# Attention of a vision-transformer layer: one copy per Gram product, keys copied later, score products ahead of the value projections

## The chip, the cores and the metric

The kernel runs on one core of one Trainium2 chip. The metric is the time of one execution on the device, in microseconds (us). A core has the matrix engine TensorE (PE in the profile, its weight loads PEld), VectorE (DVE), ScalarE (ACT), GpSimd (POOL) and SyncE (SP), which issues DMAs. Each engine works through its own list of instructions in order; semaphores tie the lists together.

## The reference

The whole is one layer: patch embedding, attention with landmarks and an iterated pseudo-inverse, and a mixture of experts. The change lies in the attention's first half.

```
h = patches(x) @ W.T + b;  h = concat([cls_tok, h])      # 16 images, 65 tokens of 192
qkv = layernorm(h) @ qkv_w + qkv_b                       # 12 heads of 16
S    = q @ k.T                                           # scores, 65 x 65 a head
expS = exp(max(S - rowmax(S), -88))
pinv = moore_penrose_iter_pinv(expS, 6)
prod = expS @ (pinv @ (expS @ [v, 1]))
ctx  = prod[..., :-1] / max(prod[..., -1:], 1e-8)
h = h + ctx @ proj_w + proj_b
h = h + moe(layernorm(h))                                # top 2 of 8 experts
```

With 65 tokens each landmark is a token of its own, so one matrix of exponentials X per head serves for all three uses. The kernel forms X.T X (65 columns, the Gram matrix) and X.T [v, 1] (17 columns) in one product, 82 columns a head, and works on Gram matrices from there.

## The kernel before, in words

Sixteen images are handled as eight pairs; `m` is the image in the pair. The order of each engine's work is written out by hand, in one function `attention(i, ...)` per engine, called for i = 0 to 7. For each pair the steps are these.

- `transpose_x` (PE), `transposed_x` (ACT): the normalised tokens `xn`, made by `normalise` (DVE, L940), are turned.
- `project_qk` (PE, into `duo`), `qk_out` (ACT, L693 and L696): queries and keys with their biases, two copies each. `spread_k` (POOL, L520) lays the keys out by blocks of heads, `kbd`, in two instructions of 520 and 260 columns.
- `project_v` (PE, into `bank2` or `bank3`, L1451 and L1452) and `values` (DVE, L1003).
- `scores(i, m)` (PE, L1517): 65x65 scores of 12 heads into the PSUM tile `sx[m]`, in 8 matmuls.
- `maximum(i, m)` (DVE): row maximum L962, difference L965, clamp at -88 L970. Then `exponential` (ACT, L702).
- `transposes(i, m)` (PE, L1525) back into `sx[m]`, and `transpose_out` (ACT, L721); `column_sums` (DVE, L1010).
- `products(i, m)` (PE, L1535): the Gram products into `sx[m]`, 6 heads to each half of the partitions, and `L1540` for the last row. `gram_out(i, m)` (ACT): for each half of the heads a copy of 65 columns a head to `gall` (L729, 64x390) and one of 17 columns to `wall` (L731, 64x102). `scores` of the next pair needs `sx[m]` free and so waits for all four copies.
- GpSimd, behind the key spread of pair 7: the projection's bias is added to all tokens (`hid`, L551 and L553). Behind the spreads of pairs 2, 3 and 4 it makes small constants and fills (L532 to L545).

`gall` is the second half of `big`, a buffer that holds expert weights otherwise; `wall` was a tile of its own. After the last pair VectorE takes maxima for the pseudo-inverse's scale (L1061 to L1075), and the Gram stage begins: `begin` (DVE, L1093) scales a pair of images out of `gall` (128x780), once for each of eight; the iteration then fills the time to about 345 us. `apply` (PE, L1678) multiplies by `wall`. Routing and the experts follow.

In pair 0 the embeddings of later pairs (`embed`, L1465) stand between the attention's steps, and the last of them releases a square root with its table loads on ScalarE (L669, L747) ahead of `gram_out(0, 0)`.

Of the kernel before, what the change touches and what calls it, by code (L numbers as in the profile page):

```python
# [23 lines left out]
B = 16  # L24
# [66 lines left out]
def build(nc, xp, cls_tok, tok_w, tok_b, qkv_w, qk_b, v_b, proj_w, proj_b, wg, bg, w1, b1, w2, b2, out):  # L91
    ctx = ExitStack()
    with ctx:
# [47 lines left out]
        big = sb("big", [128, B * H * N])  # L141
        gall = big[:, PAIRS * H * N:2 * PAIRS * H * N].rearrange("p (i h n) -> p i h n", i=PAIRS, h=H)
        wall = sb("wall", [128, PAIRS, H, VA])
# [145 lines left out]
        def sems(prefix, n):  # L289
# [20 lines left out]
        xt_done, xtv_ok, csum_ok, gram_done, g_ok, w_ok = (  # L310
            sem(n) for n in ("xt_done", "xtv_ok", "csum_ok", "gram_done", "g_ok", "w_ok"))
# [341 lines left out]
        def _(act):  # L653
# [33 lines left out]
            def qk_out(i, s):  # L687
                act.wait_ge(qk_done, i + 1)
                if not isinstance(i, int) or i > 1:
                    act.wait_ge(score_done, 2 * i - 2)  # L690
                    act.wait_ge(kbd_ok, 2 * i - 2)
                for f in range(2):
                    act.activation(qT[s][:, f].rearrange("p m n -> p (m n)"), bank[1][:, 130 * f:130 * f + 130],  # L693
                                   ACT.Identity, bias=qbs[:, f:f + 1], scale=DH ** -0.5).then_inc(q_ok, 1)
                for f, src in ((0, bank[1][:, 260:390]), (1, bank[0][:, 256:386])):
                    act.activation(kT[s][:, f].rearrange("p m n -> p (m n)"), src,  # L696
                                   ACT.Identity, bias=qkb[:, 2 + f:3 + f], scale=1.0).then_inc(k_ok, 1)
# [15 lines left out]
            def gram_out_half(m, t):  # L713
                heads = slice(HH * t, HH * t + HH)
                act.wait_ge(gram_done, 2 * (PAIRS - 1) + 1 + m * (t + 1))
                act.copy(gall[halves[m], PAIRS - 1, heads], gram[m][halves[t], :, 0:N]).then_inc(g_ok, 1)
                act.copy(wall[halves[m], PAIRS - 1, heads], gram[m][halves[t], :, N:XW]).then_inc(w_ok, 1)
# [5 lines left out]
            def gram_out(i, m):  # L723

                act.wait_ge(gram_done, 2 * i + m + 1)
                settled(act)
                for t in range(2):
                    heads = slice(HH * t, HH * t + HH)
                    act.copy(gall[halves[m], bass.ds(i, 1), heads].rearrange("p a h n -> p (a h) n"),  # L729
                             gram[m][halves[t], :, 0:N]).then_inc(g_ok, 1)  # L730
                    act.copy(wall[halves[m], bass.ds(i, 1), heads].rearrange("p a h v -> p (a h) v"),  # L731
                             gram[m][halves[t], :, N:XW]).then_inc(w_ok, 1)

            def attention(i, s, first, more):
# [5 lines left out]
                if more:  # L740
                    qk_out(i + 1, 1 - s)
                if not first:
                    gram_out(i - 1, 1)
                transpose_out(i, 0)
                if first:
                    deviation1(4)
                    act.activation(table[:, :], ident[:, 0:1], ACT.Exp)  # L747
# [9 lines left out]
            qk_out(0, 0)  # L757
# [126 lines left out]
        def _(dve):  # L884
# [179 lines left out]
            dve.wait_ge(w_ok, 2 * B)  # L1064
# [12 lines left out]
            dve.wait_ge(g_ok, 2 * B)  # L1077
# [370 lines left out]
        def _(pe):  # L1448
# [57 lines left out]
            def scores(i, s, m):  # L1506
# [5 lines left out]
                if not isinstance(i, int) or i:  # L1512
                    pe.wait_ge(g_ok, 4 * i + 2 * m - 2)
                    pe.wait_ge(w_ok, 4 * i + 2 * m - 2)
# [29 lines left out]
            def attention(i):  # L1544
# [3 lines left out]
                scores(i, s, 0)  # L1548
                if not more:
                    keep_warm(2, 1)  # L1550
# [15 lines left out]
                if more:  # L1566
                    project_v(i + 1, 0)
                if i == 0:
                    embed(7)
                scores(i, s, 1)  # L1570
                products(i, 0)
                if more:
                    project_v(i + 1, 1)
                if i < PAIRS - 2:
                    transpose_x(i + 2)
# [332 lines left out]
```

## Time and profile before

| | us |
|---|---|
| median of 3 timed runs | 498.45 (496.12, 498.55, 498.45) |
| the profiled execution, own time | 495.05 |
| its span | 493.3 |
| busy in it: PE | 449.1 (91%) |
| DVE | 335.9 (68%) |
| ACT | 279.0 (57%) |
| POOL | 252.3 (51%) |

Attention of pairs 1 to 7 lies between 37 and 113 us of the span. An engine's busy time says how full its list is; what sets the pace is seen in what each start waited for. In rows in order of time the columns are: start, duration, engine, line, operation, what it writes and reads with the shapes, and how many instructions the row merges; in square brackets the idle time of the engine before it and what ended that. Matrix products in fp32 appear as two records each.

### The profile page before, as it was taken

To read this page: it belongs to the slowest core of one execution; us is meant where nothing else is said; L and a number is where in the kernel's file an instruction comes from. 1 tells how busy PE (TensorE), PEld (TensorE's weight loads), DVE (VectorE), ACT (ScalarE), POOL (GpSimd) and SP (SyncE) were. 2 spreads that over 40 slices of the span, in tenths; PEclk is the share of its full clock that TensorE was granted. 3 is DMA by queue.
4 is the path that set the end of the run, shared out by engine and by line. 5 is a ranking of instruction groups with operands and counts; after the bars stand their busy time and mean duration, and the time that the engine had idled before them with its cause. 6 is when DMAs were issued, how large, how long until landed. Compare 5 with 4: busy or idle time off the path is not lost.

```text
span 493.3 us, 21339 instructions
## 1 busy us (share of the span) xinstructions
PE 449.1 (91%) x8723; PEld 363.2 (74%) x8723; DVE 335.9 (68%) x879; ACT 279.0 (57%) x1086; POOL 252.3 (51%) x563
## 2 busy tenths in 40 slices
PE   7998999998997899998999999998778999999991
PEld 6887777776865577676767677776467999999990
DVE  4468887897788878797897978896673433343321
ACT  1356677665686647785677756683204545544550
POOL 3111322305688737886578846884022645655642
PEclk9999999999999999998999999998579999999996
DMA  8429300001000000000000010210101223223322
GB/s 226 160 96 405 150 1 1 2 4 65 4 4 5 5 3 5 21 11 13 5 16 8 21 37 22 72 32 19 34 11 34 41 42 46 39 47 49 42 25 24
DMA packets 14768, 22.77 MB, mean 46 GB/s; under 512 B 4336, under 2 KB 11856, under 8 KB 14544
## 3 DMA queue, kind: packets, MB, share of 16 engines
q1 hardware_dynamic: 9296, 16.48, 10.0%
q0 software_dynamic: 4608, 4.72, 6.7%
q8 instruction: 70, 1.15, 0.9%
q10 hardware_dynamic: 768, 0.21, 0.2%
q14 instruction: 26, 0.21, 0.1%
HBM read 17.35 MB, written 4.06 MB: 43 GB/s over the span
## 4 chain that ended last, share of the span: by engine, by line
PE 37%; DMA 17%; POOL 14%; DVE 14%; issue 10%; ACT 7%; POOLq 0%; DVEq 0%; SPq 0%; ACTq 0%
DMA out<-area,idx_add 16%; POOL area L606 8%; PE sx L1644 7%; PE sx L1661 6%; PE sx L1651 5%; PE sx L1465 3%; POOL edge_s L586 3%; DVE front L965 3%; DVE rmax L962 2%; POOL dot_turn L588 2%; PE duo L1678 2%; PE bank L1621 2%; PE sx L1517 2%; ACT big L729 2%; DMA area<-xp 1%
## 5 line engine op out<-in xcount | busy, mean ns | idle before, releaser
L1644 PEld LDWEIGHTS sx<-area 64*64 64x64 f32 x4608 | 89.9, 135 | 28.0 <-DVE area L1122 6.5
L1644 PE MATMUL sx<-area 64*64 64x65 f32 x4608 | 93.0, 221 | 1.1 <-issue 0.5
L1661 PE MATMUL sx<-spare,outer_l 64*64 64x390 f32 x768 | 89.6, 507 | 0.0
L648 POOL DMA_INDIRECT out<-area,idx_add x24 | 40.4, 1682 | 50.2 <-DMA out<-area,idx_add 25.2
L606 POOL TENSOR_TENSOR area<-area,eye_stay 128x390 f32<-128x390 f32 x48 | 46.3, 975 | 2.0
L1122 DVE SCALAR_TENSOR_TENSOR area<-area,sx 128x780 f32<-128x780 f32 x48 | 45.9, 956 | 0.4
L633 POOL DMA_INDIRECT area<-x_rows,idx_get x24 | 24.7, 1031 | 34.6 <-DVE idx_get L1378 27.6
L867 ACT ACTIVATE area<-sx,area 128x128 f32<-128x128 f32 x144 | 39.7, 375 | 2.4 <-PE sx L1828 1.8
L588 POOL COPY dot_turn<-dot 128x1 f32<-128x1 f32 x144 | 29.2, 203 | 22.0 <-DVE dot L1143 15.4
L857 ACT COPY area<-duo 128x128 f32<-128x128 f32 x24 | 6.4, 265 | 59.3 <-PE duo L1816 59.3
L1621 PE MATMUL bank<-ident,col 64*64 64x64 f32 x384 | 30.5, 227 | 7.9 <-DVE col L1115 4.7
L1824 PE MATMUL sx<-area 128*128 128x128 f32 x288 | 36.2, 275 | 1.6 <-issue 0.8
L1824 PEld LDWEIGHTS sx<-area 128*128 128x128 f32 x288 | 35.2, 192 | 2.3 <-ACT area L859 1.2
L1661 PEld LDWEIGHTS sx<-spare,outer_l 64*64 64x64 f32 x768 | 30.3, 134 | 8.1 <-issue 1.1
L784 ACT ACTIVATE spare<-edge_y,head_of 128x65 f32<-128x65 f32 x112 | 31.5, 335 | 1.0 <-POOL edge_y L566 1.0
L784 ACT ACTIVATE spare<-edge_s,head_of 128x65 f32<-128x65 f32 x112 | 31.4, 335 | 0.0
L1135 DVE TENSOR_TENSOR spare<-edge_s,head_of 128x260 f32<-128x260 f32 (+1 forms) x48 | 28.8, 600 | 3.0 <-ACT edge_s L777 2.3
L1106 DVE TENSOR_TENSOR area<-sx,eye_gamma 128x780 f32<-128x780 f32 x32 | 30.6, 956 | 0.0
L777 ACT COPY edge_y<-bank 128x64 f32<-128x64 f32 x48 | 10.2, 212 | 34.7 <-PE bank L1621 34.1
L1621 PEld LDWEIGHTS bank<-ident,col 64*64 64x64 f32 x384 | 20.9, 134 | 11.4 <-DVE col L1115 6.7
L780 ACT ACTIVATE outer_l<-edge_y,tile_of 128x64 f32<-128x64 f32 x96 | 28.2, 341 | 1.5
L780 ACT ACTIVATE outer_l<-edge_s,tile_of 128x64 f32<-128x64 f32 x96 | 28.2, 340 | 1.5
(325 smaller groups left out, 1046.8 us busy)
## 6 DMA issues: line engine op xcount, KB each, us to landing
w2a<-w SPq DMA_DIRECT2D x1, 4608.0 KB, 14.5
area<-xp SPq DMA_DIRECT2D x8, 384.0 KB, 6.8
big<-w SPq DMA_DIRECT2D x1, 3072.0 KB, 21.9
big<-w SPq DMA_DIRECT2D x16, 96.0 KB, 2.9
front<-b SPq DMA_DIRECT2D x1, 768.0 KB, 4.1
x_rows<-front SPq DMA_DIRECT2D x16, 48.0 KB, 2.3
out<-hid SPq DMA_DIRECT2D x16, 48.0 KB, 2.0
tokw<-tok_w SPq DMA_DIRECT2D x1, 576.0 KB, 5.8
```

Of the source, the lines that this page charges most:

```text
L588: pool.tensor_copy(dst[to], dot[k][of, :]).then_inc(done, 1)
L606: pool.tensor_tensor(Yh[k][:, t], Y[k][:, t], shift[:, :].unsqueeze(1).broadcast_to([128, HH, N]), ALU.add).then_inc(yh_ok[k], 1)
L648: pool.indirect_dma_start(out=out, out_offset=bass.IndirectOffsetOnAxis(ap=idx_add[:, j:j + 1], axis=0), in_=yout[j % 2], in_offset=None, ...
L780: act.activation(outer_l[k][:, t, :], edge[:, 0:NPATCH], ACT.Copy, scale=tile_of[:, t:t + 1]).then_inc(sides_a_ok, 1)
L784: act.activation(outer_r[k][:, h, :], edge[:, :], ACT.Copy, scale=head_of[:, h:h + 1]).then_inc(sides_a_ok, 1)
L867: act.activation(hT[p][:, mt, :], HP[p][:, mt // HM, SLOTS * (mt % HM):SLOTS * (mt % HM) + SLOTS], ACT.Relu, bias=b1s[p][:, mt:mt + 1], sc ...
L1106: dve.tensor_tensor(S[k], P[k], eye_gamma[:, :].unsqueeze(1).unsqueeze(1).broadcast_to([128, 2, HH, N]), ALU.add).then_inc(x_ok[k], 1)
L1122: dve.scalar_tensor_tensor((F if last else Y)[k], old, KEEP, P[k], ALU.mult, ALU.add).then_inc(f_ok if last else x_ok[k], 1)
L1621: last = pe.matmul(edges[k][halves[u]], columns[k][halves[u]].rearrange("p t c -> p (t c)"), ident[halves[u], halves[u]], start=True, stop ...
L1644: pe.matmul(P[k][halves[t], u, h, :], src[halves[u], t, h, 0:NPATCH], src[halves[u], t, h, :], start=(h == 0), stop=False)
L1661: last = pe.matmul(P[k][halves[t], u].rearrange("p h n -> p (h n)"), outer_l[k][halves[u], t, :], outer_r[k][halves[u]].rearrange("p h n - ...
L1824: pe.matmul(HP[p][:, mt // HM, SLOTS * (mt % HM):SLOTS * (mt % HM) + SLOTS], w1s_h[p][:, SLOTS * mt:SLOTS * mt + SLOTS], xe_h, start=(mt % ...
```

## The change

Three edits. `gall` and `wall` become one buffer `gram_all` inside `big`, 82 columns a head, and each Gram half is copied by one instruction of 64x492 instead of two; one semaphore does for both. On ScalarE `qk_out` is cut in two: `q_out` stays, `k_out` moves behind `gram_out(i-1, 1)` and `transpose_out(i, 0)`. On TensorE `project_v(i+1, 0)` moves from ahead of `scores(i, 1)` to behind `products(i, 0)`, and the transposition of the next tokens from the end of a pair to behind the next pair's first scores.

```diff
-        big = sb("big", [128, B * H * N])
-        gall = big[:, PAIRS * H * N:2 * PAIRS * H * N].rearrange("p (i h n) -> p i h n", i=PAIRS, h=H)
-        wall = sb("wall", [128, PAIRS, H, VA])
+        big = sb("big", [128, E * HID + PAIRS * H * XW])
+        gram_all = big[:, E * HID:E * HID + PAIRS * H * XW].rearrange("p (i h x) -> p i h x", i=PAIRS, h=H)
+        gall, wall = gram_all[:, :, :, 0:N], gram_all[:, :, :, N:XW]
...
-            def qk_out(i, s):
+            def q_out(i, s):
                 act.wait_ge(qk_done, i + 1)
                 if not isinstance(i, int) or i > 1:
                     act.wait_ge(score_done, 2 * i - 2)
-                    act.wait_ge(kbd_ok, 2 * i - 2)
                 for f in range(2):
                     act.activation(qT[s][:, f].rearrange("p m n -> p (m n)"), bank[1][:, 130 * f:130 * f + 130],
                                    ACT.Identity, bias=qbs[:, f:f + 1], scale=DH ** -0.5).then_inc(q_ok, 1)
+
+            def k_out(i, s):
+                act.wait_ge(qk_done, i + 1)
+                if i > 1:
+                    act.wait_ge(kbd_ok, 2 * i - 2)
                 for f, src in ((0, bank[1][:, 260:390]), (1, bank[0][:, 256:386])):
...
-                    act.copy(gall[halves[m], bass.ds(i, 1), heads].rearrange("p a h n -> p (a h) n"),
-                             gram[m][halves[t], :, 0:N]).then_inc(g_ok, 1)
-                    act.copy(wall[halves[m], bass.ds(i, 1), heads].rearrange("p a h v -> p (a h) v"),
-                             gram[m][halves[t], :, N:XW]).then_inc(w_ok, 1)
+                    act.copy(gram_all[halves[m], i, heads], gram[m][halves[t]]).then_inc(g_ok, 1)
...
                 exponential(i, 0)
                 if more:
-                    qk_out(i + 1, 1 - s)
+                    q_out(i + 1, 1 - s)
                 if not first:
                     gram_out(i - 1, 1)
                 transpose_out(i, 0)
+                if more:
+                    k_out(i + 1, 1 - s)
...
                 scores(i, s, 0)
+                if i and more:
+                    transpose_x(i + 1)
...
                 transposes(i, 0)
                 if i == 0:
                     embed(6)
-                if more:
-                    project_v(i + 1, 0)
-                if i == 0:
                     embed(7)
                 scores(i, s, 1)
                 products(i, 0)
                 if more:
+                    project_v(i + 1, 0)
                     project_v(i + 1, 1)
-                if i < PAIRS - 2:
-                    transpose_x(i + 2)
```

On TensorE, around the second scores of pair 1, this stood before, from the transposes of image 0 (L1525) over the projection (L1451, L1452), the scores (L1517) and the Gram product to the first scores of pair 2:

```order
L1525 MATMUL sx<-ident,front 65x65 x12
L1451 MATMUL bank<-wqkv_h,xT_h 65x192
L1452 MATMUL bank<-wqkv_l,xT_l 65x192
L1517 MATMUL sx<-spare,front 65x260 x2
L1517 MATMUL sx<-spare,front 65x130 x2
L1535 MATMUL sx<-front 64x82 x12
L1540 MATMUL bank<-front 6x108 x2
L1451 MATMUL bank<-wqkv_h,xT_h 65x192
L1452 MATMUL bank<-wqkv_l,xT_l 65x192
L1483 MATMUL duo<-ident,xn 96x128
L1484 MATMUL duo<-ident,xn 96x128
L1517 MATMUL sx<-front 65x260 x2
```

and this stands there now:

```order
L1526 MATMUL sx<-ident,front 65x65 x12
L1518 MATMUL sx<-spare,front 65x260 x2
L1518 MATMUL sx<-spare,front 65x130 x2
L1536 MATMUL sx<-front 64x82 x12
L1541 MATMUL bank<-front 6x108 x2
L1453 MATMUL bank<-wqkv_h,xT_h 65x192
L1454 MATMUL bank<-wqkv_l,xT_l 65x192
L1453 MATMUL bank<-wqkv_h,xT_h 65x192
L1454 MATMUL bank<-wqkv_l,xT_l 65x192
L1518 MATMUL sx<-front 65x260 x2
L1518 MATMUL sx<-front 65x130 x2
L1485 MATMUL duo<-ident,xn 96x128
```

The second scores follow the transposes directly; both projections stand behind the Gram product, and the transposition of the tokens (L1485) stands behind the first scores of the next pair.

On ScalarE, from the exponential of image 0 of pair 1 to that of image 1, this stood before (`front<-duo` are the query and key copies, `front<-sx` the copy of the transposed scores):

```order
L702 ACTIVATE front<-front 65x780
L693 ACTIVATE front<-duo,qbs 128x130 x2
L696 ACTIVATE front<-duo,qkb 128x130 x2
L729 COPY big<-sx 64x390
L731 COPY wall<-sx 64x102
L729 COPY big<-sx 64x390
L731 COPY wall<-sx 64x102
L721 COPY front<-sx 65x12x65
L729 COPY big<-sx 64x390
```

and this stands there now:

```order
L706 ACTIVATE front<-front 65x780
L692 ACTIVATE front<-duo,qbs 128x130 x2
L732 COPY big<-sx 64x492 x2
L724 COPY front<-sx 65x12x65
L700 ACTIVATE front<-duo,qkb 128x130 x2
L732 COPY big<-sx 64x492 x2
L706 ACTIVATE front<-front 65x780
```

Each Gram product has two copies instead of four, and the key copies (L700) come behind the Gram copies of the pair before and the transposed scores.

## Rows read from the trace of the kernel before

**Rows 1.** Busy time of each engine, five periods of the attention loop.
```profile
core 0: us, PE busy (x) PEld busy (x) DVE busy (x) ACT busy (x) POOL busy (x), PEclk, DMA share, GB/s
44.26:95.10 50.84, 48.21 (x610) 38.21 (x611) 43.59 (x75) 36.31 (x91) 11.39 (x23) 1.00 0.19 77
```

**Rows 2.** TensorE in order of time, S1 of pair 4 to S1 of pair 5.
```profile
74.77 0.88 PE L1517 MATMUL sx<-front 64*65 64x260 f32 x8 [0.18 <-ACT wall L731]
75.58 1.08 PE L1535 MATMUL sx<-front 128*64 128x82 f32 x24
...
76.88 0.54 PE L1451 MATMUL bank<-wqkv_h,xT_h 96*65 96x192 f32 x2
...
78.11 0.88 PE L1517 MATMUL sx<-spare,front 64*65 64x260 f32 x8
79.19 0.92 PE L1525 MATMUL sx<-ident,front 65*65 65x65 f32 x12 [0.20 <-ACT front L702]
79.95 0.44 PE L1451 MATMUL duo<-xT_h,wqkv_h 96*128 96x130 f32 x2
...
81.88 1.08 PE L1535 MATMUL sx<-front 128*64 128x82 f32 x24
...
83.18 0.92 PE L1525 MATMUL sx<-ident,front 65*65 65x65 f32 x12
...
84.93 0.44 PE L1517 MATMUL sx<-spare,front 64*65 64x260 f32 x2 [0.18 <-ACT wall L731]
```

**Rows 3.** VectorE in order of time: maximum and clamp of pair 4, a normalisation.
```profile
75.68 0.97 DVE L962 TENSOR_REDUCE rmax<-sx 65x12 f32<-65x780 f32 x1 [1.09 <-PE sx L1517]
...
77.69 0.56 DVE L970 TENSOR_SCALAR front<-front 65x780 f32<-65x780 f32 x1
...
84.27 0.48 DVE L940 TENSOR_SCALAR xn<-hid,mv,rstd 128x192 f32<-128x192 f32 x1
```

**Rows 4.** TensorE before the loop: two value projections, a transposition, an embedding.
```profile
17.24 0.49 PE L1451 MATMUL bank<-wqkv_h,xT_h 96*65 96x192 f32 x2
...
18.54 0.27 PE L1483 MATMUL duo<-ident,xn 128*96 128x128 f32 x1
...
18.76 0.49 PE L1465 MATMUL sx<-tokw,area 128*128 128x192 f32 x2
```

**Rows 5.** ScalarE in order of time: key copies and transposed scores of one period.
```profile
82.89 0.61 ACT L696 ACTIVATE front<-duo,qkb 128x130 f32<-128x130 f32 x2
...
84.81 0.81 ACT L721 COPY front<-sx 65x780 f32<-65x780 f32 x1
```

**Rows 6.** Groups by line, ScalarE, 54.4 to 95 us: busy, mean ns of one.
```profile
L729 ACT COPY big<-sx 64x390 f32<-64x390 f32 x16 | 7.6, 478 | 5.3 <-PE sx L1535 5.0
...
L731 ACT COPY wall<-sx 64x102 f32<-64x102 f32 x16 | 3.8, 238 | 0.0
```

**Rows 7.** GpSimd in order of time: the two instructions of a key spread.
```profile
83.58 1.06 POOL L520 TENSOR_TENSOR front<-front,quad 128x520 f32<-128x520 f32 x1 [8.51 <-ACT front L696]
...
84.60 0.64 POOL L520 TENSOR_TENSOR front<-front,quad 128x260 f32<-128x260 f32 x1
```

**Rows 8.** All engines in order of time, start of the loop.
```profile
30.24 0.54 PE L1451 MATMUL bank<-wqkv_h,xT_h 96*65 96x192 f32 x2
...
30.94 2.12 PE L1465 MATMUL sx<-tokw,area 128*128 128x192 f32 x12
...
37.44 0.88 PE L1517 MATMUL sx<-spare,front 64*65 64x260 f32 x8 [0.74 <-ACT wall L731]
...
44.26 0.88 PE L1517 MATMUL sx<-spare,front 64*65 64x260 f32 x8 [0.44 <-ACT wall L731]
```

**Rows 9.** All engines in order of time, the end of the loop.
```profile
95.34 3.44 POOL L551 TENSOR_TENSOR hid<-hid,pb 128x1536 f32<-128x1536 f32 x1
...
98.02 1.19 DVE L970 TENSOR_SCALAR front<-front 65x780 f32<-65x780 f32 x1
```

**Rows 10.** Groups by line, GpSimd, 20 to 120 us: a constant.
```profile
L541 POOL TENSOR_SCALAR drop_s<-eye 128x64 f32<-128x64 f32 x1 | 0.4, 374 | 0.1
```

**Rows 11.** The Gram stage's first scaling: duration ns min/median/max, first and last start.
```profile
L1093 DVE TENSOR_SCALAR area<-big,cscale x8: 614/618/623, 116.3 to 285.5; 128x780 f32<-128x780 f32 x8
```

More of the change, by code:

```diff
@@ L309, in build @@
             sem(n) for n in ("score_done", "rmax_ok", "diff_ok", "clamp_ok", "exp_ok"))
-        xt_done, xtv_ok, csum_ok, gram_done, g_ok, w_ok = (
-            sem(n) for n in ("xt_done", "xtv_ok", "csum_ok", "gram_done", "g_ok", "w_ok"))
+        xt_done, xtv_ok, csum_ok, gram_done, g_ok = (
+            sem(n) for n in ("xt_done", "xtv_ok", "csum_ok", "gram_done", "g_ok"))
         gmax_ok, gmaxT_done, gscale_ok, gbc_done, cscale_ok = (
@@ L715, in gram_out_half @@
                 act.wait_ge(gram_done, 2 * (PAIRS - 1) + 1 + m * (t + 1))
-                act.copy(gall[halves[m], PAIRS - 1, heads], gram[m][halves[t], :, 0:N]).then_inc(g_ok, 1)
-                act.copy(wall[halves[m], PAIRS - 1, heads], gram[m][halves[t], :, N:XW]).then_inc(w_ok, 1)
+                act.copy(gram_all[halves[m], PAIRS - 1, heads], gram[m][halves[t]]).then_inc(g_ok, 1)
             def transpose_out(i, m):
@@ L756, in _ @@
             deviation1(2)
-            qk_out(0, 0)
+            q_out(0, 0)
+            k_out(0, 0)
             deviation1(3)
@@ L1063, in _ @@
             dve.tensor_reduce(mx3[:, 2:3], gdw[:, :, VA], AX.X, ALU.max).then_inc(gmax_ok, 1)
-            dve.wait_ge(w_ok, 2 * B)
+            dve.wait_ge(g_ok, 2 * B)
             dve.tensor_reduce(mx3[:, 1:2], wall[:, :, :, VA - 1], AX.XY, ALU.max).then_inc(gmax_ok, 1)
@@ L1076, in _ @@
             dve.wait_ge(cscale_ok, 1)
-            dve.wait_ge(g_ok, 2 * B)
             def begin_columns(g, k):
@@ L1513, in scores @@
                     pe.wait_ge(g_ok, 4 * i + 2 * m - 2)
-                    pe.wait_ge(w_ok, 4 * i + 2 * m - 2)
                 for f, cols in ((0, slice(0, 4 * N)), (1, slice(4 * N, 6 * N))):
```

## The prediction

> **What bounds the kernel now.** I read three views: the busy times by stretch, to see which engine is full in the part that the change touches; then the order in time of TensorE in one period of that part; then VectorE, ScalarE and GpSimd in the same period, for what each start waited for. S0 and S1 below are the score products of a pair's image 0 and image 1, P0 and P1 its Gram products.
>
> The change lives in the attention loop, and only there. From S1 of pair 1 to S1 of pair 6 five periods pass in 50.84 us, 10.17 us each, with TensorE recorded busy for 48.21 us of them, VectorE 43.59, ScalarE 36.31, at full clock [rows 1]. So no engine is free by much: VectorE needs about 8.7 us of a period, and the gain that any reordering can bring stops there.
>
> Two waits sit in a period. S1 of pair 5 starts at 84.93, though its predecessors on TensorE are done: it waits for the Gram copies of ScalarE [rows 2]. Those copies could not start when P1 ended (81.88 + 1.08 = 82.96), since the four bias copies of queries and keys stood ahead and ended at 82.89 + 0.61 = 83.50 [rows 2, 5]. The copies end just before the next ScalarE instruction at 84.81, and S1 starts 0.12 after that one's start [rows 5]. The second wait is S0 at 78.11, 1.23 after the projection's start at 76.88, though projection and transposition take 0.65 + 0.22 [rows 2, 4]; it too waits for Gram copies. All else in the period is TensorE running its list.
>
> **The change part by part.** *Joint copy.* A Gram copy of 390 columns takes 0.478 and its values, 102 columns, 0.238 [rows 6]: (478 - 238) / 288 = 0.833 ns per column, so one of 492 columns should take 0.478 + 102 x 0.833 ns = 0.563. Before, the two halves of a product took 1.27 in all (from 83.50 to the next instruction at 84.81 [rows 5], less a handover of 0.02 at each end). Two joint copies take 2 x 0.563 + 0.02 = 1.15 if the second waits for the first's end, as the second half does now, so 0.12 is saved each time. The Trainium skill, in "ScalarE: Activation LUTs", section What ACT_TABLE_LOAD costs, says that consecutive activations overlap by about 93 ns; by that the pair takes 1.06 and each period gains 0.09 more. The trace shows 0.833 per column as that page has it.
>
> *Keys behind the Gram copies.* The copies of P1 have only the query copies ahead now and can start right at P1's end, where they stood 0.5 behind it.
>
> *TensorE's order.* One value projection leaves the place ahead of S1, both stand behind P0, and the x transposition moves behind S0. A projection takes 0.65 (two from 17.24 to 18.54), a transposition 0.22 (18.54 to 18.76) [rows 4].
>
> The new period, from S1 = 0, each step by its distance in rows 2: P0 at 0.81 (released by the copy of the transposed scores, which starts 0.12 ahead of S1 and takes 0.81 [rows 5]); projections from 0.81 + 1.30 = 2.11 to 3.41; S0 at 3.41, since P0's copies are done at 0.81 + 1.08 + 0.04 + 1.15 = 3.08. The x transposition is at 4.22, and the next transposes at about 4.54 with 0.1 for the wait. Those also need image 1's exponential: VectorE ends the clamp at 3.48 after S1 [rows 3] and the transposes came 0.94 after that end (78.25 to 79.19 [rows 2, 3]), so 4.42: in time. Queries and keys 5.30, P1 7.23 (1.93 later), P1's end 8.31, copies 8.35 to 9.50, S1 at 9.64. TensorE itself would reach S1 at 7.23 + 1.30 + 0.76 = 9.29 plus a wait or two, 9.5. So S1 stays released by the Gram copies, at 9.64 by the rows; I take 9.7, as each of the waits along the list adds a few hundredths. That is 0.46 less a period, 2.3 over five.
>
> *Keys later: is anyone late?* The key copies now run behind the transposed scores' copy: -0.12 + 0.81 - 0.09 + 0.61 = 1.20. GpSimd starts 0.08 after (83.50 to 83.58 [rows 5, 7]) and takes 1.65 for its two instructions (83.58 to 84.60 + 0.64 = 85.24 [rows 7]), to 2.94. S0 wants the result at 3.41: covered by 0.4 to 0.5. If k copies slipped past that, each 0.1 would cost 0.1 a period.
>
> *Start of the loop.* Pair 0 has one value projection ahead of the last embedding, 30.24 to 30.94 [rows 8]: 0.70 off the way to the embedding's bias, the table load and the first Gram copies. With 0.12 from the copies S0 of pair 1 comes 0.82 earlier, near 36.6 instead of 37.44 [rows 8]. From there: transposes 1.13 later (37.73), queries and keys 0.76 (38.49), P1 1.93 (40.42), S1 1.08 + 0.04 + 1.15 + 0.14 later (42.83) instead of 44.26: 1.4 gained.
>
> *End of the loop: one shared resource.* The clamp takes 0.56 as a rule [rows 3], but 1.19 in pair 6, where it starts at 98.02 while GpSimd's long addition of the projection bias runs from 95.34 to 98.78 [rows 9]. It ended 0.43 after that addition: the clamp cannot move data while GpSimd's instruction runs. VectorE's normalisation shows the same: it started at 84.27 and ended at 84.75, 0.11 after GpSimd's first instruction of two ended (83.58 + 1.06 = 84.64) [rows 3, 7]. It got in between two queued GpSimd instructions. After the change GpSimd's key spread of pair 7 ends at S1 + 2.94 and the long addition is queued right behind it, while the clamp starts at S1 + 2.92. Both ask at the same moment. If VectorE gets in first, pair 6 loses its 0.63 stall, and the addition, now later, ends near S1 + 6.9 and holds up the following clamp (asked for near 6.4 to 6.5) by 0.36 or so: a net gain of 0.25. The normalisation's case speaks for this, so it is my case, though the margin is some hundredths. A smaller meeting of this kind, with GpSimd's six constants behind the spread in pair 2 (0.37 each [rows 10]), costs 0.1 beyond TensorE's slack.
>
> *Strided reads.* The Gram stage's first scaling reads rows of 65 at a distance of 82 now instead of 780 in a run. It takes 0.62 for 780 columns [rows 11] against 0.97 for other VectorE work of that size [rows 3]; so between 0 and 0.35 more, eight times, two of them surely on the path. I take 0: the count of rows is even and nothing else in it changes. What TensorE reads (17 columns of a head) stays contiguous.
>
> *Sum:* 1.4 + 2.3 + 0.25 - 0.1 = 3.9 us, against the profiled execution's own 495.05 (span 493.3 and 1.75 around it): 491.2. What lies behind the attention moves as a block, as its first step waits for all Gram rows. The median of the timed runs, 498.45, lies 3.4 above the profiled one and their spread is 2.4; with the same 3.9 off it becomes 494.5. About 0.5% (2.5 us) is what a measurement of this kernel can tell from no change.
>
> **The rivals.** *B, the long addition gets in first.* Then the clamp of pair 6 ends at 2.9 + 3.44 + 0.43 = 6.8 after S1 instead of 4.1 now, and the whole of 2.65 lies on the path (the exponential, transposes and P1 of this pair come behind it, and no projection fills TensorE). S1 of pair 7 is then 2.5 later instead of 0.25 earlier: the sum is 1.4 + 2.3 - 0.1 - 2.5 = 1.1, so 497.3. For it: a queued GpSimd instruction starts in the record 0.04 before its predecessor ends (84.60 against 84.64 [rows 7]), and that would be ahead of the clamp; and the clamp may ask 0.13 after its start only (0.56 less the 0.43). The Trainium skill, in "SBUF — State Buffer", section Who interferes with whom, has it that whichever of the two engines issues first takes the shared ports for the whole instruction; by recorded starts (2.90 against 2.92) that rule would give B here, 497.3.
>
> *C, TensorE has less slack than reckoned.* The list has few gaps; if the waits at P0, S0 and behind the moved transposition (its copy must pass ScalarE behind the exponential before queries and keys start at 5.3) cost 0.25 more, the period is 9.95: 1.1 instead of 2.3, total 2.7, 495.8.
>
> *E, GpSimd keeps the port through all that is queued.* This is the slower side. Place: the clamp of image 1, which now meets the end of every key spread, where before it lay 2.6 us behind (85.24 against 87.85, a period after the 77.69 in rows 3). Price: pair 6 +2.5 as in B; pair 2, six constants of 0.37, clamp held 2.1, 2.0 beyond slack; pairs 1 and 4, small fills behind the spread, 0.3 each (an estimate from rows 10). Total 1.4 + 2.3 - 2.5 - 2.0 - 0.6 = 1.4 slower, 499.9. It decides once the spread ends ahead of the clamp's request everywhere. Against it: the normalisation that got in between two queued instructions [rows 3, 7].
>
> *F, more.* Copies that overlap and no lost hundredths: a period of 9.5, total 4.9, 493.5. *G, strided reads at the slow rate:* up to 2.8 of the 3.9 given back, 497.3 with the same 1.1 as B.
>
> **How the numbers follow.** My case 0.50, B 0.22, C 0.12, F 0.06, G 0.04, E 0.06. Predicted 494.5. The case's own range is 492.5 to 496.3 (0.1 or 0.2 a period either way, and 1.2 of run spread); B and G reach 497.3, with some spread 498.4. Low end 492.0 for F. Faster by over 0.5%: my case, less the runs whose spread hides it, half of C and F: 0.57. Within 0.5%: B, G, half of C, part of my case: 0.35. Slower: part of E and spread, 0.08.
>
> **What would show it.** Right: joint copies near 0.56; S1 to S1 near 9.7 with the Gram copy as its releaser; S0 released by TensorE's own list and not by GpSimd; S1 of pair 1 near 42.8; clamp of pair 6 at 0.56 and the addition stretched or later. Wrong: a clamp of 3 to 4 us in pair 6 (B) or pair 2 (E); a period near 9.95 with S1 straight behind the transposes (C); the first scaling at 0.97 (G); S0 waiting for the key spread.

## The result, and the profile after

| | before | after |
|---|---|---|
| first timing, median of 4 runs, us | 497.38 (496.12 to 498.55) | 488.75 (486.63 to 491.25) |
| ratio after/before, 95% interval | | 0.9854 [0.9804, 0.9903] |
| profiled execution, own time | 495.05 | 486.63 |
| its span | 493.3 | 484.9 |
| mean granted clock in it | 0.960 | 0.968 |
| mean of more runs, us | 495.96 (83 runs, 491.57 to 501.47) | 490.89 (22 runs, 486.63 to 495.01) |
| their mean granted clock | 0.9607 | 0.9600 |

The changed kernel is faster: 8.6 us by the first four runs of each, 5.1 us (1.0%) by the means of more runs. The 83 are the runs of before made beside the experiments below; the 22 hold the first four runs of after, and without these its mean is 491.3 and the difference 4.6. Five of the 83, and one run of e2 below, lie over 1.5% above the fastest of their kernel and count as slow: the means include them, the ratios to before leave them out, and without them the mean of before is 495.68 and the difference 4.8. The predicted 494.5, with a low end of 492.0, was too high by each of these. The attention loop first, in the changed kernel's own profile. Busy time in the five periods from S1 of pair 1 to S1 of pair 6 (the columns of [rows 1]):

```profile
core 0: us, PE busy (x) PEld busy (x) DVE busy (x) ACT busy (x) POOL busy (x), PEclk, DMA share, GB/s
42.47:91.02 48.55, 47.80 (x611) 37.94 (x611) 44.28 (x77) 35.23 (x71) 11.70 (x22) 1.00 0.21 85
```

TensorE is busy for 47.80 of 48.55, where it was 48.21 of 50.84: 0.75 us of gaps are left of 2.63. In order of time, TensorE in the changed kernel, one period from S1 to S1:

```profile
71.63 0.88 PE L1518 MATMUL sx<-front 64*65 64x260 f32 x8
...
73.76 0.54 PE L1453 MATMUL bank<-wqkv_h,xT_h 96*65 96x192 f32 x2
...
75.21 0.88 PE L1518 MATMUL sx<-spare,front 64*65 64x260 f32 x8
...
76.28 0.87 PE L1526 MATMUL sx<-ident,front 65*65 65x65 f32 x12
...
78.94 1.08 PE L1536 MATMUL sx<-front 128*64 128x82 f32 x24
...
80.24 0.92 PE L1526 MATMUL sx<-ident,front 65*65 65x65 f32 x12
...
81.32 0.88 PE L1518 MATMUL sx<-spare,front 64*65 64x260 f32 x8 [0.16 <-ACT big L732]
```

The period is 81.32 - 71.63 = 9.69. S0 at 75.21 carries no bracket: it starts behind the projections by TensorE's own list. S1 at 81.32 waits 0.16 for the Gram copies. ScalarE's joint copies in the same period:

```profile
79.49 0.60 ACT L692 ACTIVATE front<-duo,qbs 128x130 f32<-128x130 f32 x2
80.12 1.15 ACT L732 COPY big<-sx 64x492 f32<-64x492 f32 x2
81.29 0.81 ACT L724 COPY front<-sx 65x780 f32<-65x780 f32 x1
```

Two copies in 1.15, as computed; they start at 80.12, 0.10 behind P1's end at 80.02, with only the query copies ahead of them. They end at 81.27 and S1 follows 0.05 later; the transposed scores' copy stands directly behind them.

Behind the attention, the first scaling of each group of the Gram stage is a mark that both profiles have (L1093 before, L1095 after). Of the kernel before, then of the changed one:

```profile
116.32 0.62 DVE L1093 TENSOR_SCALAR area<-big,cscale 128x780 f32<-128x780 f32 x1
...
167.32 0.61 DVE L1093 TENSOR_SCALAR area<-big,cscale 128x780 f32<-128x780 f32 x1
...
225.04 0.61 DVE L1093 TENSOR_SCALAR area<-big,cscale 128x780 f32<-128x780 f32 x1
...
282.24 0.61 DVE L1093 TENSOR_SCALAR area<-big,cscale 128x780 f32<-128x780 f32 x1
```

```profile
111.82 0.62 DVE L1095 TENSOR_SCALAR area<-big,cscale 128x780 f32<-128x780 f32 x1
...
162.57 0.61 DVE L1095 TENSOR_SCALAR area<-big,cscale 128x780 f32<-128x780 f32 x1
...
218.70 0.62 DVE L1095 TENSOR_SCALAR area<-big,cscale 128x780 f32<-128x780 f32 x1
...
274.01 0.61 DVE L1095 TENSOR_SCALAR area<-big,cscale 128x780 f32<-128x780 f32 x1
```

The lead is 4.50, 4.75, 6.34 and 8.23 us, and 8.4 at the end of the spans. The attention gave 4.5; 3.7 more came in a stage whose list of instructions is the same in both. The stretches where the lead grew, in the profile of before:

```profile
167.00:171.00 4.00, 2.42 (x70) 1.38 (x66) 3.71 (x10) 2.01 (x8) 3.37 (x12) 0.96 0.00 0
171.00:174.00 3.00, 3.00 (x53) 2.35 (x49) 1.38 (x7) 1.31 (x6) 0.75 (x4) 0.50 0.02 5
...
228.00:232.00 4.00, 3.83 (x73) 3.10 (x77) 2.62 (x9) 1.54 (x7) 1.72 (x7) 0.58 0.02 6
```

and of the changed kernel, at its own second passage between groups and over the whole from 12 us on:

```profile
217.00:221.00 4.00, 2.73 (x68) 1.83 (x68) 3.71 (x11) 2.06 (x9) 3.56 (x10) 1.00 0.04 8
...
12.00:320.00 308.00, 291.10 (x7225) 221.60 (x7227) 260.43 (x614) 206.78 (x776) 174.12 (x458) 1.00 0.14 47
```

At a passage TensorE is busy for 2.4 to 2.7 us of 4, as it waits for VectorE and GpSimd. In the profile of before the granted clock then stood at 0.50 (1.2 instead of 2.4 GHz) for three microseconds, and at the next passage at 0.58 over four; in that of after it stayed at 1.00 from 12 to 320 us. The two falls are worth what the lead grew across them, 1.6 and 1.9 us. Whether they belong to the kernel or to the execution is the first thing that the experiments had to settle.

### The profile page after: what moved, and what is told of

It is laid out like the page before. It is cut to its first block, busy times and chain, and to the rows that moved or that the text cites. A ratio compares the mean times of both kernels' runs of the same rounds, so it can differ in the third digit from the quotient of the medians.

```text
span 484.9 us, 21299 instructions
## 1 busy us (share of the span) xinstructions
PE 444.4 (92%) x8723; PEld 359.6 (74%) x8723; DVE 338.6 (70%) x879; ACT 277.5 (57%) x1054; POOL 252.2 (52%) x563
## 3 DMA queue, kind: packets, MB, share of 16 engines
q8 instruction: 70, 1.15, 1.0%
## 4 chain that ended last, share of the span: by engine, by line
PE 46%; POOL 14%; DMA 13%; DVE 12%; issue 8%; ACT 6%; POOLq 0%; DVEq 0%; SPq 0%; ACTq 0%
DMA out<-area,idx_add 11%; POOL area L606 8%; PE sx L1643 7%; PE sx L1660 6%; PE sx L1650 4%; PE sx L1467 3%; POOL edge_s L586 3%; PE sx L1823 3%; PE sx L1518 3%; POOL dot_turn L588 2%; PE duo L1838 2%; PE duo L1677 2%; PE sx L1827 2%; PE bank L1620 2%; ACT big L732 2%
## 5 line engine op out<-in xcount | busy, mean ns | idle before, releaser
L1643 PEld LDWEIGHTS sx<-area 64*64 64x64 f32 x4608 | 87.2, 134 | 27.6 <-DVE area L1124 6.5
L1643 PE MATMUL sx<-area 64*64 64x65 f32 x4608 | 90.4, 219 | 0.9 <-DVE area L1095 0.4
L1660 PE MATMUL sx<-spare,outer_l 64*64 64x390 f32 x768 | 87.2, 499 | 0.0
L648 POOL DMA_INDIRECT out<-area,idx_add x24 | 39.2, 1632 | 50.5 <-DVE area L1436 39.1
L1137 DVE TENSOR_TENSOR spare<-edge_s,head_of 128x260 f32<-128x260 f32 (+1 forms) x48 | 30.2, 629 | 1.7 <-ACT edge_s L780 0.9
L1137 DVE TENSOR_TENSOR spare<-edge_y,head_of 128x260 f32<-128x260 f32 (+1 forms) x48 | 26.3, 548 | 4.3 <-ACT edge_y L780 3.3
```

The source lines that it names most:

```text
L648: pool.indirect_dma_start(out=out, out_offset=bass.IndirectOffsetOnAxis(ap=idx_add[:, j:j + 1], axis=0), in_=yout[j % 2], in_offset=None, ...
L1137: dve.tensor_tensor(outer_r[k][:, skip:HH, :], edge[:, :].unsqueeze(1).broadcast_to([128, HH - skip, N]), head_of[:, skip:HH].unsqueeze(2) ...
L1643: pe.matmul(P[k][halves[t], u, h, :], src[halves[u], t, h, 0:NPATCH], src[halves[u], t, h, :], start=(h == 0), stop=False)
L1660: last = pe.matmul(P[k][halves[t], u].rearrange("p h n -> p (h n)"), outer_l[k][halves[u], t, :], outer_r[k][halves[u]].rearrange("p h n - ...
```

## The experiments

The experiments ran on three chips, each with its own runs of the kernel before beside them (29, 31 and 23), and a ratio is always to those. Theory L: the falls come by chance in either kernel, and the change is worth what the attention shows. Theory C: the passages of before always fall, and the changed kernel's don't. The text compares means, since the times scatter; "at 0.960" is the mean moved to one granted clock by the slope of before's 83 runs, 0.32 us less for each 0.001 of clock. The correlation of time and clock over them is -0.80, so the clock goes with about two thirds of the variance and not with all of it.

| run | n | median | mean | clock | at 0.960 | ratio to before, 95% |
|---|---|---|---|---|---|---|
| before, all | 83 | 496.01 | 495.96 | 0.9607 | 496.2 | |
| after, all | 22 | 491.25 | 490.89 | 0.9600 | 490.9 | |
| before_again | 12 | 496.84 | 496.32 | 0.9602 | 496.4 | 1.0022 [0.9990, 1.0055] |
| after_again | 12 | 492.43 | 492.01 | 0.9581 | 491.4 | 0.9911 [0.9877, 0.9946] |
| e3_before_warm | 12 | 496.05 | 496.09 | 0.9598 | 496.0 | 1.0004 [0.9976, 1.0032] |
| e4_after_warm | 6 | 488.39 | 488.16 | 0.9668 | 490.3 | 0.9841 [0.9792, 0.9891] |
| e1_joint | 10 | 494.20 | 493.65 | 0.9603 | 493.7 | 0.9967 [0.9931, 1.0003] |
| e2_order | 10 | 495.72 | 495.75 | 0.9579 | 495.1 | 1.0002 [0.9973, 1.0031] |
| e5_keys | 10 | 497.45 | 497.36 | 0.9559 | 496.1 | 1.0039 [1.0010, 1.0068] |
| e6_proj | 10 | 495.59 | 495.71 | 0.9606 | 495.9 | 0.9993 [0.9967, 1.0019] |
| e7_order_wait | 12 | 493.61 | 492.90 | 0.9618 | 493.5 | 0.9942 [0.9910, 0.9975] |
| e8_after_wait | 6 | 491.12 | 490.34 | 0.9603 | 490.4 | 0.9896 [0.9834, 0.9958] |
| e9_best | 12 | 489.82 | 490.02 | 0.9596 | 489.9 | 0.9884 [0.9846, 0.9921] |
| after_third | 6 | 489.86 | 490.00 | 0.9610 | 490.3 | 0.9897 [0.9846, 0.9947] |

The correction takes away too much where a kernel's own stall lowers the clock (e2, e5); there the plain mean counts.

### Both kernels again

> The kernel before, once more, for the granted clock beside each run's span. The profiled execution of before had two stretches of the Gram stage at a granted clock of 0.79 (168 to 176 us and 224 to 232 us), the profiled one of after had none there; between the first scalings of the two the lead grows from 4.5 to 8.2 us. Theory L (luck): the clock falls at the passages between groups in some executions and not in others, whatever the kernel, at 1.6 to 1.9 us each. Then the times of one kernel scatter with the granted clock, and the fastest executions of this one come near 491.5 us (495.05 less 3.5). Theory C (cause): the kernel before always has its two falls. Then no execution comes below 495.

> The changed kernel once more. Theory L: some executions of it have falls too, the slow ones of its runs (490 to 491 us) show a lower granted clock than the fast ones (486.6), and the fastest of both kernels differ by 4.5 to 5 us. Theory C: the falls do not occur, the clock is the same in all runs and the difference of the medians stays near 8.5 us.

The ratio of the repeat is 0.9911, not 0.9854: the first four runs of after lay at the low side of its own scatter. The fastest run of before over all three chips is 491.57, where theory L had 491.5 and theory C nothing below 495. Windows of after_again's profile, the same instructions as after:

```profile
8.00:12.00 4.00, 4.00 (x17) 4.00 (x15) 1.34 (x5) 0.00 (x0) 0.00 (x0) 0.57 1.14 253
12.00:216.00 204.00, 192.21 (x4138) 149.03 (x4141) 169.37 (x386) 135.29 (x451) 99.19 (x245) 1.00 0.16 58
...
220.00:224.00 4.00, 2.87 (x72) 2.26 (x72) 3.71 (x11) 1.93 (x9) 3.35 (x10) 0.90 0.01 2
224.00:228.00 4.00, 4.00 (x82) 3.00 (x78) 2.01 (x10) 1.79 (x9) 0.72 (x4) 0.68 0.02 4
```

Here the changed kernel falls as well, at its second passage, and once more at 8 to 12 us, ahead of everything that was changed. The early one is worth 1.4: the first scaling starts at 113.21 instead of 111.82. In before_again there was one fall at this stage instead of two, at another place:

```profile
204.00:208.00 4.00, 4.00 (x97) 3.01 (x98) 1.57 (x6) 1.14 (x5) 2.01 (x6) 0.57 0.02 4
```

That one came inside a group, behind a stretch with TensorE busy for 3.67 us of 4, and e6 has the same. So the place and the number differ between executions of one kernel. Theory C falls, L stands: most of the scatter of 10 us goes with the granted clock, and at equal clock the change is worth 496.2 - 490.9 = 5.3 us.

The attention can be taken free of this, from the first scores of pair 0, ahead of all that was changed, to the first scaling. Their start in before and in after:

```profile
20.80 0.88 PE L1517 MATMUL sx<-front 64*65 64x260 f32 x8
```

```profile
20.79 0.88 PE L1518 MATMUL sx<-front 64*65 64x260 f32 x8
```

From there the first scaling comes 95.5, 95.4 and 95.4 us later in before, before_again and e3, and 91.0 later in each of after, after_again, after_third and e4. So the attention's gain is 4.4 to 4.5 us, whichever two of these profiles are compared.

### Filling the passages

Six products of 128x128 whose result nobody reads, spread over five places at each of the three passages; in e3 on the kernel before, in e4 on the changed one. The first two of the five places:

```diff
+                        keep_warm(2, 1)
                         last_edge(g - 1, 1)
+                        keep_warm(1, 1)
```

> The kernel before, with six 128x128 products that nobody reads put into TensorE's idle times at each of the three passages between groups. They take 0.22 to 0.28 us each and most lie in waits of 0.4 to 0.8, so the passages should take at most 0.3 us more each. Theory L and C both say that the clock then stays at 1.00 there, if it is the low activity at the passages that lowers it: time near 491.5 to 492.5 us, 4 to 5 less than before, with little scatter. If the fall has another reason (what the engine did there plays no part), the falls stay and the time is that of before or 1 us more.

> The changed kernel with the same six filling products at each passage. Theory L: both kernels are freed of their falls, so this one is 4.5 to 5 us under the kernel before with the same fill, near 487, and its slow executions (490 to 491) vanish. Theory C: it gains nothing on the changed kernel, whose median stays 488 to 489, and stands 4.5 to 5 under the filled kernel before as well; the changed kernel's own executions then show no fall to be cured. Rival: the filling products stand in the way of the edge products and cost 0.3 us at each passage, 1 us in all.

e3's profile has no fall from 12 to 320 us, and its 12 runs scatter by 0.7 (standard deviation) where before's scatter by 2.1; but the mean is unmoved, 496.09, where 491.5 to 492.5 was expected. Behind the Gram stage the clock falls in every profile: over 340 to 360 us, in the projection and the routing, it is 0.50 to 0.67 in all fourteen. How long it stays low behind that differs, here in before and then in e3:

```profile
360.00:380.00 20.00, 15.26 (x128) 13.12 (x127) 11.27 (x31) 4.42 (x17) 5.98 (x5) 0.87 0.10 25
```

```profile
360.00:380.00 20.00, 15.68 (x109) 13.56 (x108) 10.43 (x28) 3.50 (x13) 5.82 (x5) 0.67 0.10 25
```

From the fourth mark to the end of the span before takes 211.1 us, before_again 213.2 and e3 214.5; after takes 210.9, after_again 213.6, after_third 212.1, e4 214.0 and e8 215.2. From the first mark to the fourth e3 is 2.8 us shorter than before (163.1 against 165.9), and it lost more than that here; the two profiles first compared happen to be the shortest of all fourteen behind the Gram stage. A part of the scatter between executions thus lies in the routing, which the fill doesn't touch; whether the fill itself lengthens it was not tried.

e4 lies 3.9 under after_again, with a clock of 0.9668. The same fill in e9 (below) lies level with after_third, where a gain of 1.5 to 4 was expected. The fill seems to take the scatter away in one kernel and to gain in one of three comparisons: what it is worth is not settled. It doesn't bear on the change: e4 against e3 is 7.9 us by the means, 5.7 at equal clock.

### One part at a time

e1 has the joint copies alone (first part of the diff, with `scores` waiting on one semaphore), e5 the later keys alone, e6 TensorE's order alone, e2 keys and order together with four separate copies.

```diff
 e5, e2
-                    qk_out(i + 1, 1 - s)
+                    q_out(i + 1, 1 - s)
...
+                if more:
+                    k_out(i + 1, 1 - s)
 e6, e2
-                if more:
-                    project_v(i + 1, 0)
...
+                    project_v(i + 1, 0)
                     project_v(i + 1, 1)
```

> The joint buffer and the joint copies alone, in the order of the kernel before. My steps: each product's copies take 1.15 us instead of 1.27, P1's still stand behind the key copies, so S1 to S1 goes from 10.17 to 10.05; S1 of pair 1 to the first scaling takes 0.9 less in all. Rival (not additive): TensorE has the projection ahead of S1 and reaches it at nearly the same time, so the period stays at 10.1 or more. The time is 0.5 to 1.2 us less than before, which the clock's falls hide.

> Both reorderings, with the two separate copies kept and wall as a tile of its own. My steps: S1 at 7.23 + 1.08 + 0.04 + 1.27 + 0.14 = 9.76 after the last, with the hundredths of the waits a period of 9.82 (changed kernel 9.70, before 10.17); time 3 to 3.5 us less than before. Rival: TensorE was the limit of the changed kernel, then the period here is 9.70 too and the joint copy brings nothing.

> On the kernel before, only the key copies moved behind the Gram copies and the transposed scores. My steps: P1's Gram copies end near 9.6 after the last S1, but TensorE has a projection between the transposes and S1 and comes there at 9.8 to 9.95: S1 is released by TensorE's own list, period 9.9 to 10.0, about 1.2 us less to the first scaling. Rival: the Gram copies alone set the pace, and the whole gain of the order (period 9.8) is here.

> On the kernel before, only TensorE's order is changed (projection behind P0, transposition of the tokens behind S0). My steps: S1 waits for the Gram copies that stand behind the key copies as before, so the period stays 10.17 (or 10.25, as S0 comes later); only the start gains its 0.7 (last embedding earlier), S1 of pair 1 near 43.5. Rival: the projection ahead of S1 was the cost, and the period falls to 9.8 here.

The period in their profiles, against 10.17 of before and 9.71 of after: e1 9.97, e5 9.93, e6 10.39, e2 9.87. The joint copy is worth 0.20, where its shorter copies give 0.12 and 10.05 was expected. All of it lies between P1 and S1 (2.85 instead of 3.05), and the rest stands between copy and scores, in e1 around S1 of pair 5:

```profile
83.89 1.15 ACT L728 COPY big<-sx 64x492 f32<-64x492 f32 x2
...
85.06 0.81 ACT L720 COPY front<-sx 65x780 f32<-65x780 f32 x1
...
85.09 0.88 PE L1511 MATMUL sx<-spare,front 64*65 64x260 f32 x8
```

S1 starts 0.03 behind the start of the transposed scores' copy, which comes directly behind the Gram copies. Before it was 0.12 [rows 2, 5]. With one semaphore to wait for and a different last copy, the handover is 0.09 shorter, and 0.12 + 0.09 = 0.21. Which of the two differences does it was not tried.

The TensorE order by itself costs 0.22 a period; with the keys moved it gains 0.06 more than the keys alone. Why, e6's rows of TensorE at pair 1 show:

```profile
39.90 1.08 PE L1535 MATMUL sx<-front 128*64 128x82 f32 x24
...
42.98 0.88 PE L1517 MATMUL sx<-spare,front 64*65 64x260 f32 x8 [0.86 <-ACT wall L731]
```

S1 waits 0.86 for the Gram copies, since these still stand behind the key copies, and the projection that used to fill this wait has gone. The three parts, -0.20, -0.24 and +0.22, sum to -0.22 where all together give -0.46: the order is worth something only once the copies come early.

The times are worse than the periods say: e5 is slower than before, and e2 level with it, where 3 to 3.5 us less was expected. e2 around the end of the loop, VectorE's clamp of pair 6 and GpSimd's long addition:

```profile
96.54 3.42 POOL L551 TENSOR_TENSOR hid<-hid,pb 128x1536 f32<-128x1536 f32 x1
...
96.57 3.81 DVE L977 TENSOR_SCALAR front<-front 65x780 f32<-65x780 f32 x1
```

The addition starts 0.03 ahead, and the clamp of 0.56 takes 3.81. That is rival B of the prediction: S1 of pair 6 to S1 of pair 7 takes 13.30 in e2 and 12.63 in e5 (clamp 3.53, the addition 0.32 ahead), against 9.78 before, so that the price was 3.5 and 2.9 where B had 2.5. The clamp itself ends 6.72 behind S1 in e2, as B has it (6.8). The rest of the 3.5 lies behind it: TensorE, left idle, has a granted clock of 0.88, 0.50 and 0.76 in the three stretches of 4 us from 100 us in e2; in e7 below, without the stall, it stays at 1.00. The same two instructions in the changed kernel:

```profile
93.94 0.56 DVE L973 TENSOR_SCALAR front<-front 65x780 f32<-65x780 f32 x1
...
93.99 3.83 POOL L551 TENSOR_TENSOR hid<-hid,pb 128x1536 f32<-128x1536 f32 x1
...
97.53 0.71 DVE L973 TENSOR_SCALAR front<-front 65x780 f32<-65x780 f32 x1
```

Now the clamp is 0.05 ahead, has its 0.56, and the addition pays (3.83 instead of 3.42). What decides it is the handover of 0.09 just seen. Both chains start at the transposed scores' copy of ScalarE, in e2 and then in the changed kernel:

```profile
93.54 0.81 ACT L725 COPY front<-sx 65x780 f32<-65x780 f32 x1
```

```profile
90.99 0.81 ACT L724 COPY front<-sx 65x780 f32<-65x780 f32 x1
```

From it the addition is at 3.00 in either kernel (96.54 - 93.54 and 93.99 - 90.99), through key copies and key spread. The clamp, through S1, maximum and difference, is at 3.03 in e2 and 2.95 in the changed kernel. In after_again the two starts are 95.35 and 95.40, in e4 93.69 and 93.73.

### Taking the meeting away

e7 is e2 with GpSimd's addition held until the clamp of pair 6 is done; e8 is the changed kernel with it held until the clamp of pair 7.

```diff
 e7
+            pool.wait_ge(clamp_ok, 14)
 e8, e9
+            pool.wait_ge(clamp_ok, 15)
```

> The kernel with both reorderings and separate copies, and GpSimd's long addition made to wait for the clamp of pair 6, image 1. Theory P (port): there the addition starts 0.03 us ahead of the clamp (96.54 against 96.57) and the clamp then takes 3.81 instead of 0.56; with the wait it takes 0.56 again, S1 of pair 6 to S1 of pair 7 goes from 13.3 to 9.4 to 9.6, and the time falls by 3.5 to 3.9 us, 3 under the kernel before. Rival: the long clamp is due to something else in that order (ScalarE's or TensorE's), then the passage stays at 13.

> The changed kernel with the long addition waiting for the clamp of pair 7, image 0. Theory P: the clamp of pair 7 takes 0.56 instead of 0.71 and the passage to the last S1 falls by 0.1 to 0.2 us from 9.33; the addition (3.4 us) then ends ahead of the last clamps. Too little to be told in the time. Rival: the addition is late now and meets the last two clamps, up to 0.5 us lost.

> The same with the filling products at the passages between groups. With theory L (falls by chance, cured by the fill) it is 1.5 to 4 us faster than the changed kernel on this chip, mean near 488, and its runs lie within 4 us of each other. Rival: the gain of the filled kernel in the run before was chance of six executions, and it is level with the changed kernel.

> The changed kernel on the same chip, as the measure for the others of this call and for the gain over the kernel before: by my terms 3.9 us, by the traces 4.5 to the first scaling, so a ratio of 0.990 to 0.992.

VectorE and GpSimd in e7:

```profile
94.82 0.56 DVE L978 TENSOR_SCALAR front<-front 65x780 f32<-65x780 f32 x1
...
98.38 1.04 DVE L978 TENSOR_SCALAR front<-front 65x780 f32<-65x780 f32 x1
```

```profile
95.55 3.45 POOL L552 TENSOR_TENSOR hid<-hid,pb 128x1536 f32<-128x1536 f32 x1 [0.73 <-DVE front L978]
```

One wait, no other change: the clamp is back at 0.56, the passage from S1 to S1 at 9.84 instead of 13.30, and the ratio goes from 1.0002 to 0.9942. B's mechanism and price are shown. The passage was expected at 9.4 to 9.6; the addition, late now, holds the clamp of pair 7 at 98.38 to 1.04. In the changed kernel the wait has little left to gain (e8: both clamps at 0.56, first scaling at 111.41 against 111.82 and 111.67), and e8, e9 and after_third have means within 0.35 of each other. No version clearly beats the changed kernel.

## Why the prediction was wrong, point by point

**The step that failed: from the profiled execution to the timed median.** The sum gave 491.2 for an execution like the profiled one (495.05). I then moved it to the median of three runs, 498.45, and allowed 1.2 either way for the spread of runs. Before's 83 runs have their mean at 495.96 and a standard deviation of 2.1: that median lay 2.5 high, and the profiled execution lay 0.9 low. With a scatter of 10 us, a median of three fixes the base to a microsecond or two only. Of the 5.75 between 494.5 and 488.75, 2.5 is this base, 2.1 is that the first four runs of after lay under its mean of 490.9, which is luck, and 1.1 is that the change is worth 5.1 by the means and not 3.95. From a base of 495.96 the same terms give 492.1.

**"What lies behind the attention moves as a block": failed too.** The clock at the passages and in the routing doesn't move as a block: 3.7 of the 8.2 us up to the fourth mark came there, and from it to the end single executions differ by up to 4.9 (210.9 to 215.7). I read the granted clock of the attention's window only; the two falls stood in the profile of before and the range took no account of them. As they come in either kernel, they widen the range; nothing here shows that they move its middle. A small rest is not explained: the first group of the Gram stage takes 51.00 from mark to mark before and 50.75 after. From the group's second scaling on, it takes 50.3 to 50.7 in six profiles with the old buffer and 49.8 to 50.2 in seven with the joint one, but 49.8 in e5, which has the old one too. So the layout is not shown to be the cause.

**The start, 1.4: undersized, it was 1.7 to 1.8.** S1 of pair 1 was expected at 42.83 and came at 42.47, from 44.26 [rows 8]; counted from the first scores of pair 0, before_again and after_again differ by 1.66. In the changed kernel, TensorE and ScalarE at the start:

```profile
32.66 0.88 PE L1518 MATMUL sx<-front 64*65 64x260 f32 x8 [0.45 <-DVE hid L915]
...
35.08 1.14 ACT L732 COPY big<-sx 64x492 f32<-64x492 f32 x2
...
36.37 0.88 PE L1518 MATMUL sx<-spare,front 64*65 64x260 f32 x8
```

S0 of pair 1 came 1.07 earlier (36.37 for 37.44) where 0.82 was expected: it no longer waits for the copies at all, the projections ahead of it fill that time. The other part, S0 to S1, is 6.10 where the sum had 6.23.

**Five periods, 2.3: right in the sum, partly by luck.** 50.84 became 48.55, 2.29. 9.70 was expected and 9.69 to 9.76 measured. By its steps two small errors cancel: P1 ends 8.39 behind S1 and its copies start at 8.49, where I had 8.31 and 8.35, and S1 follows the copies by 0.05 and not by 0.14. S1 is still released by the Gram copies, S0 by TensorE's own list, and the key spread hides.

**Joint copies, 0.12 each: right in the copy, too small in effect.** Two take 1.15, so the copies of 0.563 don't overlap. The copies of the kernel before, from the end of the key copies on, show both cases:

```profile
83.53 0.48 ACT L729 COPY big<-sx 64x390 f32<-64x390 f32 x1
83.91 0.24 ACT L731 COPY wall<-sx 64x102 f32<-64x102 f32 x1
84.17 0.48 ACT L729 COPY big<-sx 64x390 f32<-64x390 f32 x1
```

The two of one half overlap by 0.10 (83.53 + 0.48 against 83.91); the next half's copy starts 0.02 behind the end of the one ahead (83.91 + 0.24 against 84.17). The Trainium skill, "ScalarE: Activation LUTs", section What ACT_TABLE_LOAD costs, has consecutive activations overlap by about 93 ns. That agrees within a half and not from one half to the other, and the joint copies are two halves; by the skill's figure they would also have come to 1.03 and not the 1.06 that the prediction gave. Rival F, 9.5 a period with copies that overlap, fell. Alone the joint copy was worth 0.20 a period and not 0.12, by the shorter handover.

**The shared port, +0.25 at the end: right in kind, it was 0.45.** The last passage went from 9.78 to 9.33. I had the clamp get in ahead of the addition, by a margin of some hundredths, and gave B 0.22. The margin measured is 0.05, and it exists by the handover that got shorter, of which the prediction knew nothing: that it came out this way was luck. The clamp of pair 7 was held to 0.71 instead of the 0.9 expected. e2 and e5 show how close B was: the later keys without the joint copies fall into it, with TensorE's new order (e2) and without (e5).

**Pair 2's constants, 0.1: they cost nothing, but four fills behind a spread cost 0.06.** The period with the six constants is 9.70 and its clamp takes 0.56. The one period of 9.76 is that from S1 of pair 3 to S1 of pair 4, where four short fills stand behind the key spread:

```profile
64.80 0.86 DVE L973 TENSOR_SCALAR front<-front 65x780 f32<-65x780 f32 x1
```

```profile
64.83 0.15 POOL L544 MEMSET col<- 128x64 f32 x1
...
65.09 0.15 POOL L545 MEMSET col_f<- 128x64 f32 x1
```

This clamp starts 0.03 ahead of the first fill, the spread still running, and yet ends 0.42 behind the last of the four, as the long clamps end 0.42 behind the addition. So it did not get in between the queued instructions. Rival E had 0.3 for each of two places with fills: the clamp is longer by 0.30 here and by 0.11 in pair 1 (0.67 at 45.40), and the path by 0.06 here and by nothing there. At the six constants and at the long addition E was wrong. after_again and after_third show the same 0.86 and 9.76.

**The strided reads, 0: right.** The first scaling reads rows at a distance of 82 as fast as a run:

```profile
L1095 DVE TENSOR_SCALAR area<-big,cscale x8: 615/620/623, 111.8 to 277.3; 128x780 f32<-128x780 f32 x8
```

against 614/618/623 in [rows 11]; G fell. C fell: no period of 9.95.

Together the attention gave 4.50 where the sum had 3.85 (start 0.4 and end 0.2 more).

## What to carry to other kernels

Before adding a gain to a measured time, ask how the timed runs of that kernel scatter and what they scatter with: here the mean granted clock, listed beside each run, went with about two thirds of the variance, and two profiles could be compared only stage by stage from a common mark. Where the granted clock is below 1.00 in a stretch that the change doesn't touch, that stretch's difference belongs to the execution until a repeat shows it again.

A reordering and the shortening that makes room for it must be judged together: one part alone was slower by 0.22 a period, and two together lost 3.5 us at a meeting of two engines that all three just avoid. Where a margin of hundredths decides such a meeting, one wait on the engine that has time takes the matter out of chance.

## What the runs showed of the hardware

- A VectorE clamp that moves 65x780 in 0.56 takes 3.53 to 3.81 when GpSimd's addition of 3.42 starts ahead of it in the record, by 0.03 in e2 and 0.32 in e5; when the clamp starts 0.05 ahead it takes 0.56 and the addition 3.83, 0.4 longer. The Trainium skill, "SBUF — State Buffer", section Who interferes with whom, says that whichever of the two issues first takes the shared ports for the whole instruction. The runs agree for the addition, to within these 0.03 to 0.05 us. They don't agree by recorded starts for the fills: the clamp at 64.80 starts 0.03 ahead of four of them and is held to 0.86. The normalisation that got in between two queued GpSimd instructions [rows 3, 7] is thus no general case; what tells the two apart was not tried.
- TensorE's granted clock fell in some executions and not in others of the same kernel: at 8 to 12 us (0.57 in after_again and e3; in after_again the first scaling came 1.4 us later), and at the passages between groups, behind stretches with TensorE busy for 2.4 to 2.9 of 4 us (down to 0.50, 1.6 to 2.3 us lost), while after has such stretches at 2.7 to 2.9 and no fall; inside a group in before_again and e6, behind 3.67 of 4. A stall by contention brought a fall of its own behind it (e2, 0.50 at 104 to 108 us), so that its price was more than the stall.
- The first 24 embedding products take 4.14 us in after and 5.82 in after_again, where the record has the clock at 0.57; they take 5.75 to 5.80 in e1 and e2 too, where it has 1.00. So a recorded 1.00 at the start of a program did not show that nothing was lost there.
- A score product that waits for one joint copy starts 0.05 behind its end, one that waits for two separate copies 0.14 behind the last one's end. Over a period this is nearly as much as the copies themselves gave.
